# A stack of four graph layers: held loads, statistics counted per graph, the first norm on GpSimd, and new engine orders

**Trace summary.** The page is one execution under the profiler, slowest core; times in us unless marked ns, Lnnn a source line. Parts: engine busy times, 40 slices in busy tenths (PEclk is TensorE's granted clock), DMA queues, the critical chain, the costliest instruction groups (busy, mean ns, idle before and its releaser), DMA issues.

```text
span 176.2 us, 3616 instructions; the slowest of 8 cores (171.1 to 176.2 us)
## 1 busy us (share of the span) xinstructions
PE 166.6 (95%) x1250; PEld 116.7 (66%) x1250; DVE 139.4 (79%) x424; ACT 122.1 (69%) x219; POOL 100.7 (57%) x107
## 2 busy tenths in 40 slices
PE   7999996999989999999999999997999999999993
PEld 7988985985544545544545545543664689999993
DVE  0637579949998977997769769999899999995632
ACT  2053949478959998587777767539977979679540
POOL 1203538528994597958588597254574925427500
PEclk9999997599999999999999999999999999999999
DMA  4989820000021312114441714030211000010003
GB/s 87 219 97 321 240 77 0 0 4 2 10 49 29 61 37 60 35 29 98 50 89 30 91 32 89 0 61 4 60 30 32 4 0 2 4 60 0 36 27 119
DMA packets 20593, 10.01 MB, mean 57 GB/s; under 512 B 17888, under 2 KB 18400, under 8 KB 20576
## 3 DMA queue, kind: packets, MB, share of 16 engines
q1 hardware_dynamic: 20576, 9.78, 25.6%
HBM read 4.54 MB, written 1.05 MB: 32 GB/s over the span
## 4 chain that ended last, share of the span: by engine, by line
PE 49%; DVE 20%; ACT 11%; SPq 7%; DMA 6%; issue 5%; POOL 1%; DVEq 0%
DMA x<-x_in 6%; DVE rgate L461 3%; PE ps_R L844 3%; PE ps_R L846 3%; PE ps_R L845 3%; ACT rows L618 3%; PE ps_Z L844 3%; PE ps_Z L846 2%; PE ps_Z L845 2%; DVE state L480 2%; PE ps_Z L766 2%; PE ps_T L766 2%; SPq L212 2%; SPq L215 2%; DVE agg_lo L455 2%
## 5 line engine op out<-in xcount | busy, mean ns | idle before, releaser
L269 POOL TENSOR_TENSOR norm_rstd<-norm_var,minus_half 128x4 f32<-128x4 f32 (+1 forms) x18 | 17.9, 993 | 36.9 <-DVE norm_var L357 22.9
L300 POOL TENSOR_TENSOR kept<-zgate,state 128x512 f32<-128x512 f32 x20 | 26.0, 1298 | 11.1 <-ACT zgate L681 11.1
L295 POOL TENSOR_TENSOR state_lo<-state,state_hi 128x512 f16<-128x512 f32 x20 | 23.3, 1167 | 11.6 <-ACT state_hi L666 9.8
L618 ACT ACTIVATE rows<-x,norm_shift,norm_rstd 128x128 f32<-128x128 f32 x48 | 19.8, 482 | 10.3 <-POOL norm_shift L272 10.2
L345 DVE BATCH_NORM_STATS2 norm_stats<-x 128x6 f32<-128x128 f32 x64 | 14.1, 280 | 9.4 <-DMA x<-x_in 9.1
L675 ACT ACTIVATE rgate<-ps_R,brz,gscale 128x512 f32<-128x512 f32 x20 | 15.5, 773 | 5.1 <-PE ps_R L846 4.8
L461 DVE SCALAR_TENSOR_TENSOR rgate<-ps_H,bhn,rgate 128x512 f32<-128x512 f32 x20 | 14.9, 744 | 4.3 <-ACT rgate L675 3.3
L681 ACT ACTIVATE zgate<-ps_Z,brz,gscale 128x512 f32<-128x512 f32 x20 | 15.4, 772 | 2.6 <-PE ps_Z L846 2.5
L670 ACT ACTIVATE agg_hi<-ps_Q 128x512 f16<-128x512 f32 x20 | 11.9, 593 | 6.2 <-PE ps_Q L865 6.1
L455 DVE TENSOR_TENSOR agg_lo<-ps_Q,agg_hi 128x512 f16<-128x512 f32 x20 | 13.7, 685 | 1.1 <-ACT agg_hi L670 0.9
L864 PE MATMUL ps_Q<-pattern,node_hi 128*128 128x128 f16 x80 | 11.1, 219 | 0.4 <-issue 0.2
(11 more groups left out here) (299 smaller groups left out, 493.1 us busy)
## 6 DMA issues: line engine op xcount, KB each, us to landing
x<-x_in SPq DMA_DIRECT2D x4, 256.0 KB, 9.8
adjT<-adjT_in SPq DMA_DIRECT2D x4, 256.0 KB, 10.1
adj<-adj_in SPq DMA_DIRECT2D x4, 256.0 KB, 10.5
out<-hid SPq DMA_DIRECT2D x3, 256.0 KB, 2.5
fold_pack<-fold_in SPq DMA_DIRECT2D x1, 512.0 KB, 6.4
late_pack<-late_in SPq DMA_DIRECT2D x1, 448.0 KB, 10.1
node_hi<-state_hi SPq DMA_TRANSPOSE x16, 2.4
node_lo<-state_lo SPq DMA_TRANSPOSE x16, 2.5
```

Of the source, the lines that this page charges most:

```text
L269: nc.gpsimd.tensor_tensor(at(n.rstd, part), at(n.var, part), at(minus_half, part), ALU.pow)\
L295: nc.gpsimd.tensor_tensor(state_lo[g][:], state[g][:], state_hi[g][:], ALU.subtract).then_inc(state_ready, 1)
L300: nc.gpsimd.tensor_tensor(kept[g][:], zgate[g][:], state[g][:], ALU.mult).then_inc(kept_done, 1)
L618: last = nc.scalar.activation(of(rows, b), of(x, b), ACT.Relu, bias=n.shift[:, b:b + 1], scale=n.rstd[:, b:b + 1])
```

**Timings so far.**

| | before |
|---|---|
| timed, median of 3 | 175.24 us (174.01 to 175.28) |
| span of the profiled execution, slowest core | 176.2 us |
| spans of the 8 cores in it | 171.1 to 176.2 us |
| mean granted TensorE clock, core 0 / the others | 0.979 / 0.998 to 1.000 |
| TensorE matmuls busy | 166.6 us (95%) |
| VectorE busy | 139.4 us (79%) |
| ScalarE busy | 122.1 us (69%) |
| GpSimd busy | 100.7 us (57%) |
| chain that ended last: PE / DVE / ACT / DMA / SyncE's queue | 49% / 20% / 11% / 6% / 7% |

**Computes.**

```python
h = maximum(layernorm(x), 0)                       # first norm
x = x + relu(concat([h, (adj / (rowsum(adj) + 1e-8)) @ h]) @ W0 + bias0)
h = maximum(layernorm(x), 0)                       # GRU layers
A = (adj != 0)
for l in range(5):
    agg = A.T @ (h @ weight[l])
    r, z = sigmoid(gates of agg and h);  n = tanh(i_n + r * h_n)
    h = (1 - z) * n + z * h
x = x + h * mask
h = maximum(layernorm(x), 0)                       # Laplacian layer, has its own norm of h
x = x + softplus(xn @ W_self + (I - D_out adj D_in) @ xn @ W_neigh)
h = maximum(layernorm(x), 0)                       # last layer
x = x + relu(((1 + eps) * h + adj @ h) @ W1 + b1) @ W2 + b2
```

**Modification.**

1. SyncE issues the load of x0, then waits until TensorE has done its first 18 fillers, and issues the rest in a new order.
2. VectorE's `bn_stats` and `bn_aggr` count per graph, and the variance calls are separate entries in its list.
3. The first norm goes from ScalarE (`Relu` with scale and shift) to GpSimd (`(x - mean) * rstd`), without its shift; the clipping at zero is done by ScalarE's copy out of PSUM after the turn.
4. All lists have a new order, waits inside TensorE's helpers are reordered, PSUM banks are assigned anew, and the filler calls are others: before 136, 17, 7, 22, 9 in the first part and 7, 8, 19, 14, 12 in the last; after 18, 74, 10 in the first and 14 in the last.

```diff
@@ SyncE
+            def pace_loads():
+                sp.wait_ge(first_fillers, 1)
-            load_x(0); load_fold(); load_hh(); load_columns(); load_l0(); load_adjT(0); load_x(1); load_adj(0); load_adjT(1); load_x(2); load_adj(1); load_adjT(2); load_adj(2); load_x(3); load_adjT(3); load_adj(3); load_late()
+            load_x(0); pace_loads(); load_fold(); load_hh(); load_x(1); load_adjT(0); load_l0(); load_columns(); load_x(2)
+            load_x(3); load_adjT(1); load_late(); load_adjT(2); load_adjT(3); load_adj(0); load_adj(1); load_adj(2)
+            load_adj(3); turn_high(2); turn_low(2); ...
@@ GpSimd
+            def normal0(g):
+                pool.wait_ge(norm0.rstd_ready, g + 1)
+                for b in GROUPS[g]:
+                    last = nc.gpsimd.tensor_scalar(of(rows, b), of(x, b), norm0.mv[:, b, 0:1], norm0.rstd[:, b:b + 1],
+                                                   ALU.subtract, ALU.mult)
+                last.then_inc(norm0.rows_ready, 1)
-            identity(); root0(0); root0(1); add_bias(0); root0(2); root0(3); add_bias(1); root1(0); add_bias(2); node_low(0)
...
+            identity(); root0(0); normal0(0); root0(1); normal0(1); add_bias(0); root0(2); normal0(2); add_bias(1)
+            root1(0); root0(3); normal0(3); node_low(0); root1(1); state_low(0); add_bias(2); add_bias(3); node_low(1)
...
@@ VectorE
                 for b in part:
-                    last = nc.vector.bn_stats(n.stats[:, b, :], of(x, b))
-                last.then_inc(n.stats_done, 1)
+                    nc.vector.bn_stats(n.stats[:, b, :], of(x, b)).then_inc(n.stats_done, 1)
...
-                dve.wait_ge(n.stats_done, g + 1)
                 for b in parts[g]:
-                    last = nc.vector.bn_aggr(n.mv[:, b, :], n.stats[:, b, :])
-                last.then_inc(n.moments_done, 1)
+                    dve.wait_ge(n.stats_done, b + 1)
+                    nc.vector.bn_aggr(n.mv[:, b, :], n.stats[:, b, :]).then_inc(n.moments_done, 1)
...
-            constants(); statistics0(0); extreme_of_fold(); extreme_of_hh(); peak_of_row(); statistics0(1); nonzero(0)
-            sum_rows(0); scales(); statistics0(2); split_low(0); gather(0); statistics0(3); close0(0); statistics1(0)
...
+            constants(); statistics0(0); variance0(0); extreme_of_fold(); extreme_of_hh(); statistics0(1); variance0(1)
+            peak_of_row(); bound_of_folds(); peak_of_all(); scales(); scales_bounded(); scales_inverted(); scales_set()
+            statistics0(2); column_sums(0); sum_rows(0); invert_rows(0); variance0(2); statistics0(3); gather(0)
+            scales_last(); close0(0); statistics1(0); sum_rows(1); variance1(0); variance0(3); invert_rows(1); gather(1)
...
@@ ScalarE
-                nc.scalar.activation(across(rowsT, GROUPS[g]), bank_of["l0_turn"][g][:], ACT.Copy).then_inc(l0_rowsT_done, 1)
+                nc.scalar.activation(across(rowsT, GROUPS[g]), bank_of["l0_turn"][g][:], ACT.Relu).then_inc(l0_rowsT_done, 1)
...
-            first_table(); normal0(0); l0_rowsT(0); l0_own(0); l0_neigh(0); split_high(0); normal0(1); split_high(1)
...
+            l0_rowsT(0); l0_own(0); l0_neigh(0); l0_rowsT(1); l0_own(1); l0_neigh(1); split_high(0); split_high(1)
...
@@ TensorE
+            def start_fillers():
+                warm("T", 18).then_inc(first_fillers, 1)
...
-            warm("T", 136); l0_turn(0); row_of_extremes(); warm("Q", 17); spread_peak(); add_rows(0); l0_products(0)
-            l0_owns(0); fold(0); warm("Z", 7); l0_sum(0); warm("J", 22); l0_turn(1); add_rows(1); l0_products(1); l0_owns(1)
-            l0_turn(2); l0_sum(1); l0_products(2); l0_owns(2); l0_turn(3); add_rows(2); fold(1); add_rows(3); transposes(0)
-            warm("Q", 9); l0_products(3); aggregate(0); ...
+            start_fillers(); warm("T", 74); fold(0); warm("T", 10); l0_turn(0); fold(1); row_of_extremes(); add_rows(0)
+            spread_peak(); l0_owns(0); l0_products(0); l0_turn(1); l0_sum(0); l0_owns(1); l0_products(1); add_rows(1)
+            l0_turn(2); l0_sum(1); add_rows(2); add_rows(3); l0_products(2); transposes(0); l0_owns(2); l0_turn(3)
+            aggregate(0); ...
...
-            ... warm("I", 7); l2_turn(1); out_turn(2)
-            warm("Q", 8); l2_products(1); message_n(19); l2_sum(1); mix(0); lap_turn(3); warm("I", 19); hide0(0)
-            out_turn(3); hide1(0); l2_turn(2); warm("Q", 14); l2_products(2); project(0); l2_sum(2); l2_turn(3); mix(1)
-            l2_products(3); warm("Q", 12); l2_turn(4); l2_sum(3); ...
+            ... l2_turn(1); out_turn(2); l2_products(1); message_n(19)
+            lap_turn(2); lap_turn(3); l2_sum(1); mix(0); warm("Z", 14); hide1(0); out_turn(3); l2_turn(2); hide0(0)
+            l2_products(2); project(0); l2_sum(2); l2_turn(3); mix(1); l2_products(3); l2_turn(4); l2_sum(3)
...
```

More of the change, by code:

```diff
@@ L44 @@
 LAST_PIECE = [max(p for p, group in enumerate(PIECE_GROUP) if group == g) for g in range(NG)]
[L47 to L62, removed]
+BANK_OF = dict(l0_turn="Q X Q I".split(),
+               l0_products="Q T Q J".split(),
+               l0_owns="J X X Z".split(),
+               l0_sum="J X J H".split(),
+               message_n="X J T J T J T X J X T X J X T J X J I X".split(),
+               out_turn="I X T T".split(),
+               lap_turn="I T R Q".split(),
+               l2_turn="I J H Z Q".split(),
+               l2_products="R I I T I".split(),
+               l2_sum="T H I X H".split(),
+               mix="J H Q I Z".split(),
+               hide0="R R T H I".split(),
+               hide1="Z Q Q X Q".split(),
+               project="X J Z Q H".split(),
+               fold="Z H I X I".split(),
+               add_rows="I I I J".split())
 FOLD_PACK = dict(ihT=GATES * P, msgT=LAYERS * P)
@@ L275, in root0 @@
             def root0(g):
-                root(norm0, GROUPS, g)
+                part = GROUPS[g]
+                if g == 0:
+                    pool.wait_ge(half_set, 1)
+                pool.wait_ge(norm0.var_ready, g + 1)
+                nc.gpsimd.tensor_tensor(at(norm0.rstd, part), at(norm0.var, part), at(minus_half, part), ALU.pow)\
+                  .then_inc(norm0.rstd_ready, 1)
+            def normal0(g):
[4 more added lines that the diff above has]
+                last.then_inc(norm0.rows_ready, 1)
             def root1(g):
@@ new lines, in _ @@
+            root1(3); keep(2); state_low(5); state_low(6); keep(3); node_low(3); keep(4); state_low(7); state_low(8)
+            keep(5); root_of_sums(0); root_of_sums(1); state_low(9); root_of_sums(2); keep(6); keep(7); state_low(10)
+            keep(8); state_low(11); keep(9); root_of_sums(3); state_low(12); keep(10); state_low(13); state_low(14)
+            keep(11); keep(12); state_low(15); scale_adj(0); state_low(16); keep(13); keep(14); scale_adj(1); scale_adj(2)
+            state_low(17); keep(15); root2(0); state_low(18); scale_adj(3); keep(16); keep(17); add_loops(1)
@@ L483, in leave @@
                 ps = bank_of["out_turn"][PIECE_GROUP[p]]
-                dve.wait_ge(out_turned, PIECE_GROUP[p] + 1)
                 if p == 0:
                     dve.wait_ge(mask_ready, 1)
+                dve.wait_ge(out_turned, PIECE_GROUP[p] + 1)
                 for b in PIECES[p]:
-                    last = nc.vector.scalar_tensor_tensor(of(x, b), seat(ps, b), mask_s[:, b:b + 1], of(x, b),
-                                                          ALU.mult, ALU.add)
-                last.then_inc(x2_done, 1)
+                    nc.vector.scalar_tensor_tensor(of(x, b), seat(ps, b), mask_s[:, b:b + 1], of(x, b),
+                                                   ALU.mult, ALU.add).then_inc(x2_done, 1)
             def column_sums(g):
@@ L527, in statistics2 @@
             def statistics2(p):
-                dve.wait_ge(x2_done, p + 1)
-                raw(norm2, PIECES[p])
+                for b in PIECES[p]:
+                    dve.wait_ge(x2_done, b + 1)
+                    nc.vector.bn_stats(norm2.stats[:, b, :], of(x, b)).then_inc(norm2.stats_done, 1)
                 moments(norm2, PIECES, p)
             def clip(p):
-                dve.wait_ge(norm2.moments_done, p + 1)
                 for b in PIECES[p]:
-                    last = nc.vector.tensor_scalar(of(rows, b), of(x, b), norm2.mv[:, b, 0:1], 0.0, ALU.subtract, ALU.max)
-                last.then_inc(clipped, 1)
+                    dve.wait_ge(norm2.moments_done, b + 1)
+                    nc.vector.tensor_scalar(of(rows, b), of(x, b), norm2.mv[:, b, 0:1], 0.0, ALU.subtract, ALU.max)\
+                      .then_inc(clipped, 1)
                 nc.vector.tensor_scalar(at(inner, PIECES[p]), at(norm2.mv, PIECES[p])[:, :, 1], LN_EPS, LN_EPS ** 2,
@@ L540, in statistics_of_rows, with variance2 @@
             def statistics_of_rows(p):
-                part = PIECES[p]
[L542 to L547, removed]
-                    last = nc.vector.bn_aggr(l2_mv[:, b, :], l2_stats[:, b, :])
```

(88 more changed lines are left out.)

174 lines of the change are left out of this document (66 added, 108 removed).

**Forecast.** Bounds: the filling graph pipeline until about 36 us, TensorE and VectorE alternating to 140 us, then a full TensorE. Sum: 2.8 + 1 - 1.5 + 1 + 1.2 = 4.5 us, from 175.2 to 170.7 us, range 165.5 to 175.8 us.

**After the run.** Slower: a run takes 1.6% more time than it did.

The changed kernel is slower: 177.63 us at the median of four runs (176.76, 177.04, 178.23 and 195.22 us), against 174.74 us before. In the run of 195.22 us the four cores of one die had a mean clock of 0.80 to 0.85, and such disturbed runs are left out of every ratio and of every average over runs in this text, though not of the medians. The ratio is 1.0157, with a 95% interval of 1.0098 to 1.0216, so the change costs about 1.6%.

The account below looks back on a forecast made before the run.

Parts of the forecast that it names:

- the price of the norm on GpSimd: Pipeline fill: GpSimd's first norm takes 1.3 to 1.6 us a group; root, norm and bias in one line cost 1.5 us.
- The term for the clock: Slowest core, 28 to 36 us: an earlier, denser start may avoid 1.2 us of up to 3.4 us lost at clock 0.57.
- its rival: Fill or tail: with most fillers gone TensorE idles, its clock halves, giving 178 us; slower by over 1% had chance 0.16.
- The chance of 0.16 for slower: Whole kernel: chance 0.16 of slower by over 1%, against 0.69 for faster by over 1% and 0.15 within 1%.
- The single wait for x3: Pipeline fill: x1, x2 and x3 load ahead of all adj loads, so VectorE's 2.83 us wait goes; 2.8 us gained.
- The 1 us from the held loads: Start of the fill: holding other loads behind 18 fillers leaves the first load alone; 1 us gained.
- The 1 us of the tail: Tail: 46 fillers net go, 2.6 us at most; 1 us taken as gain, since real waits lie beneath them.

**Why the prediction was wrong.**

The main cause of the outcome is that the first norm was moved to GpSimd, on which it takes twice as long as on ScalarE. In the fill of the pipeline (the first 36 us or so) GpSimd becomes the engine that TensorE waits for, and TensorE's idle spells, behind GpSimd and behind one late load, are followed by its lower clock on seven of eight cores. The kernel went from 174.74 to 177.63 us, a ratio of 1.016. With the norm alone put back on ScalarE the ratio was 0.998. With 68 fillers alone in the idle spells it was 1.001, and with both 0.997, so the two are largely the same microseconds. The norm alone moved to GpSimd in the old kernel cost 4.8%.

Point by point:

- The term that failed is the price of the norm on GpSimd. The prediction took 1.3 to 1.6 us for a group of four graphs, from a 128x512 addition of 1.26 us, and charged 1.5 us for the whole move. The norm is four instructions of 128x128 with two scalars for each partition. They took 0.82 us each, 3.12 to 3.56 us a group, where ScalarE had taken 0.48 us each, 1.65 us a group. The square root's inverse, the norm and the bias addition of a group are then 1.03 + 3.12 + 1.27 = 5.4 us in one line. With the norm alone put back the changed kernel became 1.8%, about 3 us, faster, so the move cost twice the 1.5 us that were charged. The element rate of a long two-input operation was used for short ones with scalars, and no row showed that form on this engine. The Trainium skill, GPSIMD Engine Reference, section "Elementwise — side-by-side cycle accounting", gives about 2.6 cycles an element for `tensor_tensor` and about 1.8 in the best case. At its 1.2 GHz the estimate from it is 1.1 us for the 512-element addition, near the 1.27 us here, and 0.19 to 0.28 us for 128 elements; the trace has 0.82 us for the latter, so the measurement decides.
- The term for the clock had the wrong sign. The prediction took 1.2 us of gain from a denser start. Before, the mean granted clock over all cores and runs was 0.999; after, it was 0.982. In the runs after the change, the four core spans with a mean clock of 0.995 or more average 170.9 us and the seven under 0.974 average 174.1 us. As the slowest of eight cores is timed, a loss that falls on some cores and not on others counts nearly in full: the slowest core lost 2.5 us on average, the median core 0.6 us.
- The prediction named as its rival that TensorE idles for want of fillers and loses its clock, for 178 us. This happened in the fill, while in the tail, from whose full stretch the price was taken, the clock stayed full. That 178 lies so near the measured 177.63 us is luck: half again of ten microseconds is 5 us, which added to 175.2 us gives 180.2 and added to the forecast of 170.7 gives 175.7. Nor was it the want of fillers alone, for the old kernel kept all of its own when only the norm was moved, and every core lost clock. The chance of 0.16 for slower was too low.
- The single wait for x3, the last load of rows, went as predicted: VectorE's 2.8 us ahead of the last statistics are 0. But 2.8 us were booked as gain, and nothing came of them, for GpSimd and the new order stood next in the same path. The turn of group 3, which had waited for x3, began at 30.8 us instead of 26.6 (medians of the eight cores).
- The 1 us from the held loads came, and more: the first turn began at 9.8 us instead of 11.3 (medians). It was lost 3 us later. The row sums now stand ahead of the first products, and TensorE waited 0.97 to 2.15 us there for `adjT0`, so the first sum over neighbours began at 18.2 us instead of 17.7.
- The 1 us of the tail held: from VectorE's part in the last of the 20 recurrent steps to the last addition the kernel took 35.8 us instead of 37.3. The recurrent steps gave another 1.6 us that no term foresaw (82.7 us instead of 84.3 from the third step to the last).
- Candidates beside these stay open. From the first to the third recurrent step the changed kernel takes 17.9 us where 12.9 were taken before, and still 16.8 us with the norm back on ScalarE, so some of the new orders cost time there. VectorE's order ahead of the first reset, undone in part, gave a ratio of 1.011, with an interval that overlaps the changed kernel's. The table of ScalarE's gates is loaded for 1.28 us in front of the first gate; loaded at the start the ratio was 1.008, also overlapping. The Trainium skill, ScalarE activation tables: per-element evaluation and per-set limits, section "What a function is on this engine", gives 1283 ns for such a load, and the trace agrees with 1.28 us. The wait for `adjT0` was not removed by itself, and the release of the loads without the hold was not tried.

**What to carry to other kernels.**

Price an operation on another engine by a row of the same form there (elements in one instruction, scalars for each partition), never by the rate of a longer one, and add up that engine's whole line before an idle share is taken as room. A removed wait is worth only the distance to the next releaser on the path. Where the slowest of several cores is timed, look at the granted clock of all of them. Here 68 fillers in the waits kept them from costing a second time through the clock; where waits move, the fillers have to be placed and counted anew.

**What the runs showed of the hardware.**

- On GpSimd a 128x128 subtraction and multiplication with two per-partition scalars took 0.78 to 0.88 us, while a two-input addition on 128x512 took 1.27 us. On 128x4 a product took 0.20 us and a power (the square root's inverse) 1.03 us. The cost is neither one of elements alone nor a fixed one.
- The time that a core spent at the lower clock (1.2 GHz) in the first 48 us of one execution of the changed kernel lay between 0 and 13.8 us, and which cores lost most differed from run to run. Idle spells of TensorE of 1.1 to 2.2 us preceded the falls, but core 5 had spells of 1.1 to 1.8 us and kept the full clock. With the norm back on ScalarE three cores spent 3.4 us at the lower clock without a spell over 0.8 us ahead. With fillers, which left 0.7 us or less of each spell, seven of eight cores kept 2.4 GHz.
- VectorE's two masks of groups 1 and 2 (128x512, 0.42 us for one alone) took 2.04 us together on five cores of the changed kernel, core 1 among them, where GpSimd worked on 128x512 beside them. On the other three they took 0.84 us, and there GpSimd's addition ended about 0.2 us after the masks began; on core 1 they took 0.88 us in the run with VectorE's order changed. That the two engines hindered each other is argued from these rows, not tried by itself.
